# A decoder layer on eight cores: low parts of w2 and one bias addition go from GpSimd to VectorE, and all engines get new orders

### What does this kernel compute?

```python
scores = einsum('bid,bjd->bij', x, x); attn = softmax(scores, axis=1)
x = layernorm(x + einsum('bij,bjd->bid', attn, x))
# cross attention: 16 heads of 16, 77 context rows, masked
Q, K, V = x @ w_q.T, ctx @ w_k.T, ctx @ w_v.T            # split into heads
p = softmax(where(mask, -1e9, Q @ K.T / sqrt(16)))
x = layernorm(x + (p @ V) @ w_o.T + b_o)
# feed forward: a light part (128 hidden) and a heavy part (1024 hidden)
n = x / max(norm(x), 1e-12) * 16
ff = gelu(n*gamma @ w1 + b1) @ w2 + b2                   # light plus heavy
x = layernorm(x + ff)
```

### Which lines change?

Six of the nine w2 low parts (1, 3, 4, 5, 7, 8) go to VectorE, as does `add_bo(2)`; on GpSimd `add_bo(3)` and the second sequence's powers now precede low parts 2 and 6. The three last steps on w1 (`scale_w1(5)`, `high_w1(2)`, `high_w1(3)`) move on ScalarE from the cross attention to just ahead of the first gelu. `project_v` moves behind `score(0)` on TensorE. In the feed forward, `turn_xn(1, ...)` moves ahead of all `down` steps, and `b_residual(2)`, `b_residual(3)` and their statistics ahead of `low_hidden(0)` on VectorE. All banks and many other orders and homes change too. The core of the diff:

```diff
-HIGH_ATT_HOMES = (0, 1, 0, 0)
-HID_HIGH_HOMES = (0, 1, 1, 1, 0, 0, 0, 0, 0, 0, 1, 0, 1, 0, 1, 1, 0, 0)
+HIGH_ATT_HOMES = (0, 0, 0, 1)
+HID_HIGH_HOMES = (0, 0, 0, 0, 1, 0, 1, 0, 0, 0, 0, 1, 0, 1, 0, 0, 1, 0)
-BO_HOMES = (2, 2, 2, 2)
-W2_LOW_HOMES = (2, 2, 2, 2, 2, 2, 2, 2, 2)
+BO_HOMES = (2, 2, 1, 2)
+W2_LOW_HOMES = (2, 1, 2, 1, 1, 1, 2, 1, 1)
...
# GpSimd
             low_w1(0)
             low_w1(1)
             shift(0, 0)
-            low_w2(0)
             shift(0, 1)
+            shift(1, 0)
+            join_b2()
             add_bo(0)
-            shift(1, 0)
             add_bo(1)
             shift(1, 1)
-            join_b2()
...
             power(B, 0)
             power(B, 1)
+            add_bo(3)
+            add_b2(0)
+            add_b2(1)
+            low_w2(0)
             low_w1(2)
             low_w1(3)
-            add_b2(0)
-            add_b2(1)
-            low_w2(1)
-            low_w2(2)
-            low_w2(3)
-            low_w2(4)
-            low_w2(5)
-            low_w2(6)
-            low_w2(7)
-            low_w2(8)
-            add_bo(2)
-            add_bo(3)
             power(B, 2)
             power(B, 3)
             add_b2(2)
             add_b2(3)
+            low_w2(2)
+            low_w2(6)
...
# ScalarE
             copy_x1t(0)
-            copy_v()
+            copy_x1t(1)
+            high_q(0)
             scale_w1(0)
             scale_w1(1)
             high_w1(0)
             scale_w1(3)
             high_w1(1)
+            copy_x1t(2)
+            copy_x1t(3)
+            copy_v()
             high_w2(0)
...
             high_xn(0, 0)
             high_xn(0, 1)
+            scale_w1(5)
+            high_w1(2)
+            high_w1(3)
             gelu(0)
             high_hidden(0)
...
# VectorE
+            def add_bo(t):
+                dve.wait_ge(rows_loaded, 16)
+                dve.wait_ge(x1_ready, t + 1)
+                v.tensor_tensor(x1_bo[:, t], x1[:, t], rows_b[:, 0], ALU.add).then_inc(x1_bo_ready[1], 1)
+            def low_w2(f):
+                dve.wait_ge(w2_high, f // W2_PART + 1)
+                v.tensor_tensor(w2_l[:, f], w2_f[:, f], w2_h[:, f].bitcast(F32), ALU.subtract).then_inc(w2_low[1], 1)
...
             low_xn(0, 0)
             low_xn(0, 1)
-            low_hidden(0)
-            high_hidden(1)
-            low_hidden(1)
-            high_hidden(2)
-            low_hidden(2)
-            high_hidden(3)
-            low_hidden(3)
-            low_hidden(4)
-            low_hidden(5)
             b_residual(2)
             statistics(B, 2)
             moments(B, 2)
-            b_residual(3)
             args(B, 2)
             floor_variance(2)
-            low_hidden(6)
+            b_residual(3)
             statistics(B, 3)
             moments(B, 3)
             floor_variance(3)
+            args(B, 3)
+            low_hidden(0)
+            low_hidden(1)
             rms_norm(2)
-            args(B, 3)
-            low_hidden(7)
+            low_hidden(2)
+            low_hidden(3)
             rms_norm(3)
-            low_hidden(8)
+            high_hidden(4)
+            low_hidden(4)
+            low_hidden(5)
+            low_w2(1)
             low_xn(1, 0)
             low_xn(1, 1)
+            high_hidden(6)
+            low_hidden(6)
+            low_w2(3)
+            low_w2(4)
+            low_w2(5)
...
# TensorE
             a_context(3)
-            project_v()
+            turn_x1(1)
             query(0)
...
             score(0)
+            project_v()
...
             up(3)
+            up(4)
+            up(5)
+            up(6)
+            up(7)
+            turn_xn(1, 0)
+            turn_xn(1, 1)
+            up(8)
             down(0)
-            up(4)
-            up(5)
-            up(6)
-            up(7)
             down(1)
+            up(9)
+            up(10)
+            up(11)
             down(2)
...
```

More of the change, by code:

```diff
@@ L69 @@
 A_SCORE_BANKS = (0, 1, 2, 3)
[L70 to L75, removed]
-SCORE_BANKS = (0, 0, 0, 0)
[L77 to L83, removed]
-BIASED = (False, False, False, False)
-X1T_HOMES = (0, 1, 0, 0)
-HIGH_Q_HOMES = (1, 0, 0, 0)
-PT_HOMES = (0, 0, 0, 0, 0, 0, 0, 0, 0, 0, 0, 0, 1, 1, 0, 1)
-HIGH_ATT_HOMES = (0, 1, 0, 0)
-HID_HIGH_HOMES = (0, 1, 1, 1, 0, 0, 0, 0, 0, 0, 1, 0, 1, 0, 1, 1, 0, 0)
+A_CTX_BANKS = (4, 5, 7, 1)
+K_BANKS = (6,)
+V_BANKS = (7,)
+SPREAD_BANKS = (6, 5, 7)
+X1T_BANKS = (0, 2, 6, 5)
+Q_BANKS = (3, 4, 4, 4)
+SCORE_BANKS = (0, 0, 0, 0)
+TURN_BANKS = (6, 5, 7, 4, 5, 7, 4, 0, 5, 7, 4, 0, 5, 6, 7, 4)
+PV_BANKS = (6, 1)
+ATT_BANKS = (2, 6, 1, 0)
+PROJECT_BANKS = (3, 2, 7, 4)
+XN_BANKS = (5, 6, 2, 7)
+UP_BANKS = (1, 3, 2, 0, 5, 6, 1, 3, 0, 5, 6, 2, 7, 3, 5, 6, 2, 4)
+DOWN_BANKS = (4, 0)
+BIASED = (False, False, False, False)
+X1T_HOMES = (0, 0, 0, 0)
+HIGH_Q_HOMES = (0, 1, 0, 0)
+PT_HOMES = (0, 0, 0, 0, 0, 0, 0, 0, 0, 0, 0, 0, 0, 1, 0, 0)
+HIGH_ATT_HOMES = (0, 0, 0, 1)
+HID_HIGH_HOMES = (0, 0, 0, 0, 1, 0, 1, 0, 0, 0, 0, 1, 0, 1, 0, 0, 1, 0)
 SHIFT_HOMES = (2, 2, 2, 2, 2, 2, 2, 2)
-A_SCALE_HOMES = (0, 0, 1, 0)
-W1_SCALE_HOMES = (0, 0, 1, 0, 0, 0)
-BO_HOMES = (2, 2, 2, 2)
-W2_LOW_HOMES = (2, 2, 2, 2, 2, 2, 2, 2, 2)
+A_SCALE_HOMES = (1, 0, 0, 0)
+W1_SCALE_HOMES = (0, 0, 1, 0, 1, 0)
+BO_HOMES = (2, 2, 1, 2)
+W2_LOW_HOMES = (2, 1, 2, 1, 1, 1, 2, 1, 1)
 SCALE_HOMES = (2, 2, 2, 2)
@@ L396, in _ @@
             power(A, 0)
+            power(A, 1)
             set_ones()
-            power(A, 1)
             power(A, 2)
@@ L556, in _ @@
             a_exponentials(1)
-            a_scale(0)
             a_scale(1)
@@ L560, in _ @@
             a_exponentials(3)
+            a_scale(2)
             a_scale(3)
@@ L570, in _ @@
             high_w1(1)
+            copy_x1t(2)
+            copy_x1t(3)
+            copy_v()
             high_w2(0)
-            high_q(1)
-            scale_w1(4)
-            copy_x1t(2)
+            high_q(2)
             high_w2(1)
-            pack_v()
-            copy_x1t(3)
-            high_q(2)
             exponentials(0, 0)
-            scale_w1(5)
+            high_w2(2)
+            exponentials(0, 1)
+            exponentials(1, 0)
             high_q(3)
-            exponentials(0, 1)
             copy_pt(0, 0)
             copy_pt(0, 1)
-            exponentials(1, 0)
-            high_w2(2)
             copy_pt(0, 2)
             copy_pt(0, 3)
+            pack_v()
             exponentials(1, 1)
+            exponentials(2, 0)
             copy_pt(1, 0)
             copy_pt(1, 1)
-            high_w1(2)
-            exponentials(2, 0)
+            exponentials(2, 1)
             copy_pt(1, 2)
-            exponentials(2, 1)
             copy_pt(1, 3)
-            high_w1(3)
+            exponentials(3, 0)
             high_att(0)
-            exponentials(3, 0)
             exponentials(3, 1)
             copy_pt(2, 0)
+            high_att(1)
             copy_pt(2, 1)
@@ L604, in _ @@
             copy_pt(2, 3)
+            copy_pt(3, 0)
             copy_pt(3, 2)
+            copy_pt(3, 3)
+            high_att(2)
             b_norm(0)
-            high_att(2)
             b_norm(1)
-            high_att(3)
             high_xn(0, 0)
             high_xn(0, 1)
+            scale_w1(5)
+            high_w1(2)
+            high_w1(3)
             gelu(0)
@@ L614, in _ @@
             gelu(1)
+            high_hidden(1)
             gelu(2)
+            high_hidden(2)
             gelu(3)
+            high_hidden(3)
+            b_norm(2)
             gelu(4)
-            high_hidden(4)
             gelu(5)
+            b_norm(3)
             high_hidden(5)
             gelu(6)
-            high_hidden(6)
             gelu(7)
[L624 to L628, removed]
             high_xn(1, 0)
             high_xn(1, 1)
+            gelu(8)
+            high_hidden(7)
             gelu(9)
-            high_hidden(9)
             gelu(10)
             gelu(11)
+            high_hidden(8)
+            high_hidden(9)
+            high_hidden(10)
             gelu(12)
-            high_hidden(11)
+            high_hidden(12)
             gelu(13)
-            high_hidden(13)
             gelu(14)
+            high_hidden(14)
             gelu(15)
+            high_hidden(15)
             gelu(16)
-            high_hidden(16)
             gelu(17)
@@ L799, in low_hidden @@
                 v.tensor_tensor(hid_l[:, s], hidden(n), hid_h[:, s].bitcast(F32), ALU.subtract).then_inc(hid_low, 1)
-            def copy_x1t(t):
-                dve.wait_ge(x1_turned, t + 1)
-                v.tensor_copy(x1T[:, t], bank(X1T_BANKS[t], DT, P)).then_inc(x1t_copied[1], 1)
             def high_q(t):
@@ L850, in _ @@
             a_diag(0)
+            a_scale(0)
             a_inverse(1)
@@ L858, in _ @@
             a_inverse(3)
-            a_scale(2)
+            a_diag(3)
             moments(A, 0)
[L861 to L864, removed]
             statistics(A, 1)
             moments(A, 1)
+            keep()
+            a_norm(0)
+            a_norm(1)
```

(219 more changed lines are left out.)

### Where does the old version spend its time?

The page is one execution under the profiler, slowest core; times in us unless marked ns, Lnnn a source line. Parts: engine busy times, 40 slices in busy tenths (PEclk is TensorE's granted clock), DMA queues, the critical chain, the costliest instruction groups (busy, mean ns, idle before and its releaser), DMA issues.

```text
span 73.7 us, 1623 instructions; the slowest of 8 cores (73.0 to 73.7 us)
## 1 busy us (share of the span) xinstructions
PE 67.1 (91%) x568; PEld 59.5 (81%) x568; DVE 50.5 (69%) x135; ACT 42.9 (58%) x97; POOL 42.7 (58%) x66
## 2 busy tenths in 40 slices
PE   5999999999999999997999999999989999999500
PEld 2378699789987889995878899999979999999400
DVE  0002879868999999999899407748946998720950
ACT  5203757239999999996447967493182758530000
POOL 6800005520999999999999999994563330000230
PEclk9999999999999999999999999999999999999995
DMA  0899999999710000000000000000000022000012
GB/s 0 234 187 236 280 253 279 329 352 300 285 43 0 0 0 9 4 0 0 0 0 0 13 0 0 0 0 0 0 0 9 0 71 71 0 0 0 0 54 88
DMA packets 3431, 5.71 MB, mean 78 GB/s; under 512 B 736, under 2 KB 1376, under 8 KB 3424
## 3 DMA queue, kind: packets, MB, share of 16 engines
q1 hardware_dynamic: 3424, 5.62, 26.0%
HBM read 5.09 MB, written 0.52 MB: 76 GB/s over the span
## 4 chain that ended last, share of the span: by engine, by line
PE 39%; POOL 36%; DVE 9%; issue 7%; ACT 4%; POOLq 1%; DVEq 0%; ACTq 0%
POOL probs L365 13%; PE psum L1159 9%; PE psum L1150 9%; POOL w_l L393 8%; POOL w_l L388 5%; PE psum L1003 5%; PE psum L1185 5%; PE psum L992 4%; POOL rstd L354 3%; POOL x_bo L360 2%; PE psum L1020 2%; DVE stats L677 2%; POOL resid L383 2%; POOL probs L372 2%; DVE xn L698 1%
## 5 line engine op out<-in xcount | busy, mean ns | idle before, releaser
L348 POOL TENSOR_TENSOR rstd<-mean_var,neg_half 128x1 f32<-128x1 f32 x8 | 4.5, 559 | 22.6 <-DVE mean_var L683 22.6
L540 ACT ACTIVATE psum<-psum,small_c 128x256 f32<-128x256 f32 x18 | 8.1, 448 | 5.6 <-PE psum L1150 5.6
L799 DVE TENSOR_TENSOR hid_l<-psum,hid_h 128x256 fp32r<-128x256 f32 x18 | 7.6, 422 | 5.2 <-ACT hid_h L552 5.0
L1150 PE MATMUL psum<-xn_h,w_h 128*128 128x256 f32 x36 | 10.2, 284 | 0.0
L1159 PE MATMUL psum<-w_h,hid_h 128*128 128x256 f32 x36 | 10.2, 283 | 0.0
L1159 PE MATMUL psum<-w_l,hid_h 128*128 128x256 f32 x36 | 10.1, 280 | 0.0
L1159 PE MATMUL psum<-w_h,hid_l 128*128 128x256 f32 x36 | 10.1, 280 | 0.0
L1150 PE MATMUL psum<-xn_l,w_h 128*128 128x256 f32 x36 | 10.0, 279 | 0.0
L1150 PE MATMUL psum<-xn_h,w_l 128*128 128x256 f32 x36 | 10.0, 278 | 0.0
L365 POOL TENSOR_TENSOR probs<-probs,row_max 128x616 f32<-128x616 f32 x8 | 9.8, 1241 | 0.0
L490 ACT ACTIVATE pT<-psum 128x384 f32<-128x384 f32 (+1 forms) x13 | 5.4, 448 | 3.0 <-PE psum L1079 3.0
(11 more groups left out here) (100 smaller groups left out, 164.2 us busy)
## 6 DMA issues: line engine op xcount, KB each, us to landing
w_f<-w SPq DMA_DIRECT2D x3, 384.0 KB, 10.5
wT<-w_att SPq DMA_DIRECT2D x4, 256.0 KB, 6.8
w_f<-w_first SPq DMA_DIRECT2D x1, 640.0 KB, 8.4
xT<-x_t SPq DMA_DIRECT2D x2, 256.0 KB, 3.8
xs<-x_tok SPq DMA_DIRECT2D x2, 256.0 KB, 4.7
w_f<-w_last SPq DMA_DIRECT2D x1, 512.0 KB, 9.1
out<-resid SPq DMA_DIRECT2D x4, 128.0 KB, 1.7
rows_b<-rows SPq DMA_DIRECT2D x1, 384.0 KB, 11.0
```

The source lines that it names most:

```text
L348: g.tensor_tensor(rstd[:, stage, t, 0:1], mean_var[:, stage, t, 1:2], neg_half[:, 0:1], ALU.pow).then_inc(rstd_ready[stage], 1)
L540: s_.activation(hidden(n), hidden(n), ACT.Gelu, bias=small_c[:, f:f + 1]).then_inc(gelu_done, 1)
L799: v.tensor_tensor(hid_l[:, s], hidden(n), hid_h[:, s].bitcast(F32), ALU.subtract).then_inc(hid_low, 1)
L1150: e = t_.matmul(psum[:, UP_BANKS[n], 0:SEQ], w[:, d, cols], xp[:, b, d], start=(d == 0 and w is w1_h and xp is xn_h), stop=(d == DT - 1 an ...
```

### How fast was the old version?

| | before |
|---|---|
| median of 3 timed runs | 75.86 us (75.84 to 76.33) |
| the profiled execution's own time | 75.39 us |
| its span, slowest core | 73.7 us |
| PE busy from 42.5 to 54.0 us | 11.50 of 11.50 us |
| POOL busy from 22 to 34 us | 12.00 of 12.00 us |
| DVE busy from 22 to 34 us | 11.96 of 12.00 us |
| POOL, DVE, ACT busy from 42.5 to 54.0 us | 9.57, 7.05, 6.55 us |
| first up matmul starts, last down matmul ends | 42.67, 68.18 us |

### What happened to the run time?

The kernel now needs 1.6% more time.

The changed kernel took 77.11 us (median; before 75.85 in the same comparison). The ratio is 1.0164, with a 95% interval of 1.0110 to 1.0217: slower by 1.6%, above the range that was forecast. Executions in which a whole die ran at a lower clock, or that took over 1.5% longer than the kernel's fastest, are left out of all ratios and comparisons (without the one such execution the changed kernel's median is 77.10 us); of one experiment that leaves two.

A forecast was written before the change was run, and what follows sets the result against it. Full GpSimd and VectorE were taken to bound the cross attention, then full TensorE the feed forward. From 75.86 us, minus 1.35 for an earlier feed forward, plus 0.65 given back, came 75.16, say 75.2 us; range 73.9 to 76.6 us.

The forecast's parts named there:

- earlier start: Cross attention: shifts start about 1.2 us sooner, one w2 low part leaves GpSimd; feed forward starts 1.35 us earlier.
- strongest other way: Whole kernel: cross attention gains nothing, feed forward costs TensorE 1.2 us, giving 77.1 us; slower by over 1% had chance 0.21.
- a cross attention that gains nothing: Cross attention, in the opposing case: VectorE's passes bind it, so the change gains nothing there.
- late gelus: Feed forward: gelus start about 1 us later relative to the first up block, behind three weight steps and the table load.
- VectorE's longer list: Feed forward, in the opposing case: together with the late gelus it costs TensorE 1.2 us.
- the copy of v: ScalarE, cross attention: waited 1.34 us for project_v, holding up first weight copies; moving both back starts shifts 1.2 us sooner.
- give-back in the feed forward: Feed forward: new TensorE idle less the old 0.36 us is 0.55 us; with 0.1 us small waits, 0.65 us lost.
- ahead of the second sequence's turning: TensorE, feed forward: 0.6 us idle, as rms_norm(3), now behind low_hidden(3), holds the turning.
- ahead of its up blocks: TensorE, feed forward: 0.3 us idle before up(9), whose low parts queue on VectorE.
- the eight low parts of w2 on GpSimd: Feed forward: 5.63 us leading the chain of waits, yet able to give back only about TensorE's 0.36 us idle.

### Why was the prediction wrong?

**The main cause.** One addition made the kernel slower: `add_bo(2)`, which adds the output bias to the third token tile ahead of its residual. It moved from GpSimd to VectorE, right ahead of the first sequence's statistics, while GpSimd scales the probabilities back to back. Its two operands lie in SBUF, as do GpSimd's, and it ended only when a scaling had ended, 0.28 us later on every core. It took 0.81 to 0.85 us on seven cores and 2.14 us on the slowest, where it stayed out through two scalings. A VectorE addition of the same size with one operand in PSUM took 0.41 us beside the same scalings, and subtractions of the same size with both operands in SBUF took 0.41 to 0.42 us while GpSimd was idle. The slowest core's feed forward began at 43.37 us; on a core whose scalings ended at the same time, but where the addition took 0.81 us, it began at 42.09 us. The spans were 74.5 and 73.0 us. With the addition back on GpSimd the kernel took 0.9996 of the time before (0.9956 to 1.0035) instead of 1.0164 (1.0110 to 1.0217); kept on VectorE but later in its list, 0.9994 (0.9960 to 1.0028).

The Trainium skill, on the page "SBUF — State Buffer", section "Who interferes with whom", states that a VectorE instruction with two SBUF inputs contends with a GpSimd instruction that reads SBUF; the same page's section "Summary: rules for kernel authors" has the one that issues second blocked fully until the first has finished. The trace agrees that the later one is held: the addition, issued during a scaling, ended 0.28 us after a scaling's end on all eight cores. It differs on how long: the addition stayed blocked through the next scaling too, on one of eight cores in the changed kernel and on seven of eight with the addition alone in the kernel before. The measurement decides.

**The step that failed.** The prediction's sum had no term for this addition; it was put at nothing without a reason. The sum priced VectorE's new work in the feed forward and took a lump of 1.35 us for an earlier start, with VectorE's operations at their usual lengths. What the runs showed in its place is 0.81 to 2.14 us for the addition, which put the slowest core 1.28 us behind an equal one and the kernel at 77.1 us, against 75.75 us with the addition back on GpSimd. In the kernel before, VectorE adds no two SBUF tensors beside GpSimd's scalings, so the size of the wait could not be read there; what could be read was that the step enters VectorE's list where that engine leads to the norm, amid 4.79 us of GpSimd work. The 77.1 us that the prediction gave as its strongest other way matches the measured time by luck: the mechanism it named there, a cross attention that gains nothing, late gelus and VectorE's longer list in the feed forward, is not what happened.

**The earlier start, 1.35 us: right in direction, too large.** In the profiled execution with the addition back on GpSimd, the median core's feed forward began 0.65 us sooner than before (41.80 against 42.45 us). The forecast took the copy of v, which waited 1.34 us for its projection, for what holds up ScalarE's first step on w1, and so had the first shift of the scores 1.2 us sooner. With that copy moved back the step began only 0.35 us sooner (15.89 against 16.24 us) and the first shift 0.33 us (20.78 against 21.11 us), as the step now had to wait for w1 itself. Before, w1 landed at 15.0 to 15.4 us and no core waited for it; with the addition back on GpSimd it landed at 15.1 to 16.3 us and ScalarE waited for it 0.2 to 1.0 us on six of eight cores. (The moment differs between executions: with the bias addition alone moved, where ScalarE's order is that of before, w1 landed at 15.2 to 16.9 us.) The scalings ended 0.94 us sooner (37.18 against 38.12 us). Of this, 0.3 us did not reach the feed forward; VectorE then waited 0.53 us for TensorE's projection on the slowest core.

**The give-back in the feed forward, 0.65 us: too large as well.** The gelus did begin about 1 us later, 2.06 us behind the first up matmul instead of 1.09, but TensorE was not held by it. Of the idle times that it predicted, 0.6 us ahead of the second sequence's turning and 0.3 us ahead of its up blocks, only 0.25 us came, ahead of the turning. (The forecast's terms, 0.6 + 0.3 - 0.36 + 0.1, add up to 0.64 us.) From the first up matmul to the first addition of the last residuals the slowest core took 25.64 us (69.01 - 43.37) against 25.54 us before (68.21 - 42.67): 0.1 us lost, which is less than the 0.2 to 0.4 us between the cores of one run. The late gelus and the six low parts on VectorE were absorbed. (TensorE's last matmul on the slowest core of before ends at 69.23 us; the 68.18 us that the forecast counts to is where the third token tile is complete.)

**That the eight low parts of w2 on GpSimd, which led the chain of waits, could give back no more than TensorE's idle time of 0.36 us: borne out in the changed kernel.** Six of them left GpSimd, and the idle time went from 0.36 to 0.25 us. There was a little more to win, and not by the low parts: with the bias addition alone moved off GpSimd, TensorE did not idle in the feed forward at all, which took 24.8 to 24.9 us on all eight cores instead of 25.3 to 25.6. Why that is more than the idle time is open.

**The net of the rest: 0.3 us of span, and no measured time.** Over all runs the median of the longest span fell from 73.9 to 73.6 us with the addition back on GpSimd, and that of all cores from 73.5 to 72.9 us. The time itself stayed within its interval. It lies 1.7 to 2.8 us above the longest span in all these kernels, by 1.75 us in the median before, 2.26 with the addition on GpSimd, and 2.6 to 2.8 us in the changed kernel. What fills this the traces do not show. So of the 1.25 us by which the changed kernel is slower, only 0.5 us is seen in the median of the longest span (74.4 against 73.9 us); that the whole vanishes when the addition is moved is measured, how the rest of it enters is open.

### What carries over to other kernels?

Before an element-wise step moves from GpSimd to VectorE, look at where its operands lie and what GpSimd runs at that moment: here two SBUF operands beside a train of GpSimd steps cost what was left of the running step, on some cores the whole next step too, and 0.28 us more. Put such a step where GpSimd is idle (0.41 to 0.42 us here) or its steps are short (0.97 to 0.99 us beside a step of 0.74 us), or where VectorE has slack, and look at every core: a wait that hits one core in eight sets the time of the whole launch. Before a wait is counted as time that a new order wins, look at what else the waiting step needs: here the transfer of the weights became the next wait.

### What did the runs show of the hardware that had not been expected?

The blocked addition did not always get the next turn. In the changed kernel the seven cores on which it was issued 0.65 to 0.69 us after a scaling's start ran it when that scaling ended, and the one with 0.54 us had to let another scaling pass; with the addition alone in the kernel before it was issued 0.24 to 0.32 us after the start on all eight cores, and seven had to let another pass. The eighth, at 0.26 us, did not, so the moment of issue alone does not settle it, and what does is open. The scaling that it let pass was the last of its train on all eight of these cores, so the runs do not show whether it would have waited longer. Moved later in VectorE's list, where it was issued 0.03 to 0.04 us after the start of a GpSimd step, it ran at that step's end on all eight cores; there GpSimd itself had to wait 0.07 to 0.08 us for ScalarE ahead of its next step, so no step of GpSimd stood ready for the turn. GpSimd pays little: the scaling behind the addition took 1.41 instead of 1.22 us.
